# Adding two bias rows to the residual by accumulating DMA transfers instead of VectorE additions

**Trace summary.** The page is one execution under the profiler, slowest core; times in us unless marked ns, Lnnn a source line. Parts: engine busy times, 40 slices in busy tenths (PEclk is TensorE's granted clock), DMA queues, the critical chain, the costliest instruction groups (busy, mean ns, idle before and its releaser), DMA issues.

```text
span 104.4 us, 3269 instructions
## 1 busy us (share of the span) xinstructions
PE 98.0 (94%) x1302; PEld 91.0 (87%) x1302; DVE 87.3 (84%) x181; ACT 66.8 (64%) x140; POOL 61.6 (59%) x104
## 2 busy tenths in 40 slices
PE   6947999999999999999999999999999999999980
PEld 6934779797788989898989999999999999999970
DVE  0659999899999989782956899999977999998960
ACT  5157249745979798888744044447988899995000
POOL 7925755568988988678792700000445489999100
DMA  2899811299998609993000000000000005376895
GB/s 53 259 352 251 225 39 30 55 361 312 275 154 126 103 6 162 168 140 77 0 0 6 0 6 6 0 6 6 0 6 6 0 0 193 133 255 223 269 340 203
DMA packets 29394, 12.55 MB, mean 120 GB/s; under 512 B 19440, under 2 KB 29380, under 8 KB 29380
## 3 DMA queue, kind: packets, MB, share of 16 engines
q1 hardware_dynamic: 29380, 12.35, 46.1%
HBM read 8.02 MB, written 4.33 MB: 118 GB/s over the span
## 4 chain that ended last, share of the span: by engine, by line
PE 74%; DVE 10%; DMA 4%; ACT 4%; POOL 2%; issue 2%; SPq 1%; POOLq 0%
PE xT_ps L783 10%; PE y_ps L783 10%; PE o_ps L712 6%; PE o_ps L713 6%; PE pT_ps L688 5%; PE pT_ps L696 4%; PE pT_ps L689 4%; PE xT_ps L678 4%; DMA W<-in_L_attn_W_dram 4%; DVE stats L469 3%; PE pT_ps L796 2%; PE pT_ps L804 2%; PE pT_ps L798 2%; PE o_ps L798 2%; PE xT_ps L798 2%
## 5 line engine op out<-in xcount | busy, mean ns | idle before, releaser
L305 POOL TENSOR_TENSOR lo<-p,hi 128x512 fp32r<-128x512 f32 x14 | 18.2, 1324 | 19.5 <-ACT hi L440 19.4
L299 POOL TENSOR_TENSOR x<-x,ffn 128x512 f32<-128x512 f32 x16 | 20.3, 1292 | 3.2 <-ACT ffn L362 3.2
L517 DVE STREAM_TRANSPOSE p<-pT_ps 128x512 f32<-128x512 f32 x16 | 17.1, 1106 | 4.7 <-PE pT_ps L696 4.7
L611 DVE STREAM_TRANSPOSE p<-T 128x512 f32<-128x512 f32 x16 | 16.9, 1092 | 0.0
L712 PE MATMUL o_ps<-wT,hi 128*128 128x256 f32 x64 | 16.4, 291 | 0.0
L330 ACT ACTIVATE xn<-x,shift,rstd 128x256 f32<-128x256 f32 x26 | 13.7, 591 | 3.9 <-POOL shift L282 3.9
L713 PE MATMUL o_ps<-wT,lo 128*128 128x256 f32 x64 | 15.7, 283 | 0.0
L469 DVE BATCH_NORM_STATS2 stats<-x 128x6 f32<-128x256 f32 x32 | 11.3, 405 | 3.5 <-DMA x<-n_L_attn_input_data_dram 3.5
L688 PE MATMUL pT_ps<-hi,W1h 128*128 128x512 f32 x32 | 12.8, 402 | 0.8 <-ACT hi L355 0.8
L264 POOL MEMSET T<- 128x768 f32 x16 | 11.2, 742 | 3.8 <-DVE xn L529 3.8
L689 PE MATMUL pT_ps<-hi,W1l 128*128 128x512 f32 x32 | 12.6, 395 | 0.0
(11 more groups left out here) (100 smaller groups left out, 208.9 us busy)
## 6 DMA issues: line engine op xcount, KB each, us to landing
out_dram<-x SPq DMA_DIRECT2D x15, 256.0 KB, 2.5
x<-n_L_attn_input_data_dram SPq DMA_DIRECT2D x7, 512.0 KB, 6.3
T<-padded_taps SPq DMA_DIRECT2D x16, 128.0 KB
x<-n_L_attn_input_data_dram SPq DMA_DIRECT2D x2, 256.0 KB, 2.9
W<-in_L_attn_W_dram SPq DMA_DIRECT2D x2, 256.0 KB, 4.2
ffn<-in_L_ffn_weight_dram SPq DMA_DIRECT2D x1, 256.0 KB, 4.5
W1out<-in_W1out_dram SPq DMA_DIRECT2D x1, 256.0 KB, 7.9
out_dram<-x SPq DMA_DIRECT2D x2, 128.0 KB, 2.2
```

What stands on the lines that cost most here:

```text
L299: nc.gpsimd.tensor_tensor(at, at, ffn[u][:, :].rearrange("p (t c) -> p t c", t=2), ALU.add).then_inc(ffn_added[u], 1)
L305: nc.gpsimd.tensor_tensor(ylo[h][k % PAIRS][:, :], yT[h][:, k * N:(k + 1) * N], yhi[h][k % PAIRS][:, :].bitcast(f32), ALU.subtract).then_i ...
L517: V.transpose(dst.rearrange("p r b n -> p (b n) r"), pT_ps[h][:, :].rearrange("p (n i) -> p n i", i=L)[:, :, ::-1]).then_inc(p_done[h], 1)
L611: V.transpose(yT[h][:, k * N:(k + 1) * N].rearrange("p (n i) -> p n i", i=L), src).then_inc(turned[h], 1)
```

**Old kernel.**

| | before |
|---|---|
| time, median of 3 runs | 106.24 us |
| profiled execution, time / span | 106.17 / 104.4 us |
| TensorE busy | 98.0 us, 94% |
| DVE busy | 87.3 us, 84% |
| ScalarE busy | 66.8 us, 64% |
| POOL busy | 61.6 us, 59% |
| chain that ended last | PE 74%, DVE 10%, DMA 4%, ACT 4% |
| DMA | 12.55 MB, 120 GB/s |

**Computes.**

```python
xn = _layernorm(x)
p = xn @ W1 + bias1
p = band(p) + memory_weights[0] * (total - band_sum)   # 40-tap filter along time, per channel
attn = p @ W2 + bias2
ffn = einsum('bsd,od->bso', xn, ternary(weight) * alpha) + ffn_bias
return x + attn + ffn
```

**Change tried.** DVE's sixteen additions of `biasrow` go. POOL issues eight DMA transfers instead, one for each chunk, from SBUF to SBUF: the source is `biasrow`, read four times for the four tiles, and the transfer adds it to x in place. The transfers for chunks 0 to 3 are issued behind POOL's feed-forward additions for chunks 4 to 7, the other four behind the last of those. Each chunk has a semaphore of its own, and the final additions wait for it.

```diff
+            def add_biases(k):
+                for u in range(2):
+                    pool.wait_ge(ffn_added[u], k + 1)
+                nc.gpsimd.dma_start(x[:, chunk_tiles(k), :], biasrow[:, :].unsqueeze(1).to_broadcast([P, CH, D]),
+                                    accum_op=ALU.add).then_inc(biases_added[k], 16)
...
                 if 13 + k < G // GS:
                     clear_T([13 + k])
+                if k == 0:
+                    pool.wait_ge(biasrow_done, 1)
+                if k >= CHUNKS // 2:
+                    add_biases(k - CHUNKS // 2)
+            for k in range(CHUNKS // 2, CHUNKS):
+                add_biases(k)
             for h, k in HALVES:
                 if h == 0 or k >= BY_DVE:
                     y_low(h, k)
...
-            def add_biases(k):
-                for u in range(2):
-                    dve.wait_ge(ffn_added[u], k + 1)
-                    at = x[:, chunk_tiles(k, 2 * u, 2), :]
-                    V.tensor_tensor(at, at, biasrow[:, :].unsqueeze(1).to_broadcast([P, 2, D]),
-                                    ALU.add).then_inc(biases_added, 1)
             def finish(k, u):
                 dve.wait_ge(o_mm[u], CHUNKS + k + 1)
-                dve.wait_ge(biases_added, 2 * k + u + 1)
+                dve.wait_ge(biases_added[k], 16)
...
-            dve.wait_ge(biasrow_done, 1)
-            for k in range(CHUNKS):
-                add_biases(k)
             dve.wait_ge(y_done, SETS)
```

More of the change, by code:

```diff
@@ L183, in fsmn_ternary_layer @@
         consty_done = sem("consty_done")
-        biasrow_done, biases_added = sem("biasrow_done"), sem("biases_added")
+        biasrow_done, biases_added = sem("biasrow_done"), [sem(f"biases_added{k}") for k in range(CHUNKS)]
         y_mm, y_done = sem("y_mm"), sem("y_done")
@@ L663, in _ @@
                 dve.wait_ge(o_mm[1], 2 * CHUNKS + t)
-                dve.wait_ge(biases_added, 2 * CHUNKS)
+                dve.wait_ge(biases_added[CHUNKS - 1], 16)
                 at = x[:, TILES - 2 + t, :]
```

**Forecast.** TensorE, busy for 94% of the span, was taken to set the end. The sum was 106.24 us, minus 0.1 for the freed DVE, plus about 0.1: no change; 106.3 us predicted, range 105.6 to 109.5 us.

**After the run.** Change in run time: +7.9%.

The changed kernel takes 115.12 us (median of four runs, 114.95 to 115.32) against 106.6 us for the kernel before, measured again beside it: 1.0787 times as long, 95% interval 1.0737 to 1.0837. The profiled span grew from 104.4 to 112.9 us.

The account below looks back on a forecast made before the run.

Parts of the forecast that it names:

- No gain from the freed DVE: DVE, 60.01 to 69.7 us: all but 0.12 us of the 9.71 us removed turns idle; gain 0 to 0.1 us.
- POOL has room: POOL's idle 14.27 us from 59.28 us: five issues fit, each may take 2.85 us; 1 to 2 us supposed.
- The transfers end in time: Eight 512 KB transfers from 48.5 us: 6.4 us each allowed before the last chunk's sum at 100.10 us; 3 to 5 supposed.
- the slower case: Accumulation also reads the target: 7.5 us per transfer, last sum 8.4 us late at 108.5 us, about 114.6 us; slower by over 1%: 0.34.
- In idle DMA time: DMA engines, from 48.5 us: the eight transfers, 3 to 5 us each, run in idle time; no cost counted.
- The delay of POOL's additions is hidden: POOL, chunks 5 to 7: three issues between additions delay those by a microsecond or two, hidden by the later wait.

**Why the prediction was wrong.**

**The main cause.** TensorE's instructions arrive by DMA, in blocks of 16 KB, and the eight transfers fill the DMA engines while TensorE runs through its instructions fastest, in the unrolled filter. From 60 to 75 us four instruction blocks came before and two after. TensorE stood still for 5.30 us at the ends of blocks, and each time it went on 2.3 to 2.5 us after the next packet of instructions had started. The 128 matmuls behind the first gap, at a mean granted clock of 0.69, took another 1.84 us. The filter took 28.92 us in place of 21.13 us, 7.79 us of the 8.5 us by which the span grew. With the eight transfers cut to 32 KB each the kernel took 109.08 us: most of the loss went with their traffic. With half a block of instructions put ahead, the gaps moved by half a block, from behind 383 and 511 matmuls of the filter to behind 319 and 447. With the last four transfers moved to the filter's end, no new gap began while the DMA engines were empty, and the four runs took 107.72 to 112.15 us against 115.12 us.

**"No gain from the freed DVE": this held.** I forecast that nearly all of DVE's 9.71 us would become idle time, since the transposes behind wait for the filter's first half. DVE waited 15.95 us for it, and began them at 77.08 us, right behind ScalarE's copy of the filter's fourth set, which ended at 77.05 us.

**"POOL has room": this held.** The forecast was 1 to 2 us for an issue with 2.85 us to spare. Five took 7.33 us, 1.47 us each, and ended at 66.80 us, well ahead of 73.55 us, when POOL's next work came in the kernel before. That POOL then still waited 14.39 us is in part the longer filter.

**"The transfers end in time": this held.** I supposed 3 to 5 us each, with 6.4 us allowed. From the first issue at 48.7 us to the last packet at 78.6 us they took 3.7 us each, and no final addition waited for one. The 114.6 us that I gave for the slower case comes close to the measured time by accident: it had the last sum landing at 108.5 us, and it landed some 30 us earlier.

**"In idle DMA time": here the prediction failed.** I read the empty DMA engines between 57 and 79 us as room that costs nothing to fill, so the sum had no term for what the traffic does to TensorE. That term measured 7.79 us. The engines carried one small thing that TensorE lives on: a 16 KB packet of instructions every 3.5 to 4 us. The page before has it as `q8 instruction: 10, 0.16, 0.6%`, a share so small that I passed over it. That share says nothing of what a packet's lateness costs. The slower case that I named, transfers that land too late, is not what happened.

The Trainium skill, "Runtime: NRT & Kernel Launch", section "Instruction fetch mechanics", says that instructions come in 16 KiB blocks of 256 through a DMA queue that the sequencer drives itself, and that the cost of a block's end is mostly hidden. The trace agrees on the block: gaps 128 matmuls and as many weight loads apart, packets of 16 KB. The hiding held before, with no gap in the filter, and broke here, with 5.30 us.

**"The delay of POOL's additions is hidden": a smaller miss.** I forecast that issues between POOL's last additions delay those by a microsecond or two, which POOL's later wait hides. For POOL it did, but an addition of DVE came late as well. POOL's additions beside the issues took up to 3.50 us a pair in place of 2.54 us, and a tiny addition of DVE (`b1sum`) that had taken 1.18 us ended with the longest of them, after 4.17 us. From the last chunk's input transposes to the filter's start it was 9.14 us, against 8.40 us before: 0.74 us. With plain copies, and with transfers of 32 KB, it was 8.40 us as before, and POOL's pairs took at most 2.55 and 3.05 us. The Trainium skill, "SBUF — State Buffer", section "SBUF: two separate sides", has a DVE operation with two inputs in SBUF and a GpSimd operation that reads SBUF exclude each other; the trace fits that, as `b1sum` also ended with POOL's pair in those two runs, but no run tried it apart.

**What stays open.** What it is about the transfers that delays a block is not fully shown. It is not their bytes alone: transfers of a sixteenth of the bytes that still held 82.9% of the DMA engines let no block start from 62 to 68 us. Nor does it take a deep backlog: with at most two transfers in flight 4.5 us of gaps remained. The packets of instructions started late and then took about 1 us as before; what holds back their start was not found, nor was it tried whether transfers issued by SyncE do the same.

**What to carry to other kernels.**

As this kernel shows, idle DMA engines are not free room where an engine runs through unrolled instructions quickly: count its instructions per microsecond, find its instruction packets in the DMA queues, and reckon with stops at the ends of blocks if other transfers fill the engines. Gaps that the profile puts down to "issue", spaced by a constant number of instructions, are the sign of it. Put bulk transfers where each instruction lasts longer: with the last four issued later, TensorE ran 172 matmuls, most of them of the output product, in 15 us beside full DMA engines without a gap. Leave cheap work on an engine that would only wait.

**What the runs showed of the hardware.**

- An accumulating transfer of 512 KB occupied the DMA engines for about 3.7 us (26.1% of the 112.9 us span by eight) and landed after 5.6 us as the first of its queue, after 8.5 us in the median; as plain copies the eight took 11.5% of the engines' span.
- The Trainium skill, "DMA: Bandwidth & Descriptors", section "Anatomy of one DMA — SWDGE (gpsimd) path", fits a transfer that GpSimd issues with 2.0 us plus its bytes at 436 GB/s: as an estimate 3.2 us for 512 KB. The measured 5.6 us of the first accumulating one is longer.
- Eight accumulating transfers of 32 KB landed after 4.6 us in the median and took 7.1% of the engines' span, over a quarter of what transfers of sixteen times the bytes took.
- A packet of 16 KB of TensorE's instructions took about 1 us with the DMA engines empty or full; behind each gap of the kernel after, TensorE went on 2.3 to 2.5 us after a packet's start.
- The granted clock fell after the gap of 2.53 us (0.69 in the stretch behind it) and was 1.00 again in the gap after that and behind it.
